# Text layers: the residual sum between VectorE's two reciprocals in three items of eight, and the main keys on ScalarE behind the queries

**Trace summary.** How to read it: one execution, slowest core, us unless ns; L and a number is a source line. 1 busy time by engine, 2 the same in 40 slices (tenths; PEclk the granted TensorE clock), 3 DMA queues, 4 the chain that set the end, 5 groups by cost and what they waited for, 6 DMA issues and landing times.

```text
span 1928.8 us, 66079 instructions
## 1 busy us (share of the span) xinstructions
PE 1812.8 (94%) x24670; PEld 1352.1 (70%) x24670; DVE 1458.5 (76%) x3742; ACT 1333.9 (69%) x3003; POOL 1344.5 (70%) x1766
## 2 busy tenths in 40 slices
PE   5799999999999999999999999968899999999988
PEld 3677777777777777777777777735566666666666
DVE  4788888888888888888888887646666656665642
ACT  2487778777887777877777776136676767677752
POOL 6788888888888888888888887625555545554443
PEclk8799999999999999999999999989999999999989
DMA  7100000200002000020000010357656655565520
GB/s 238 44 28 17 19 18 20 73 17 19 17 20 74 17 20 19 17 74 18 19 20 17 17 31 27 122 159 198 172 149 154 163 148 151 153 164 148 140 61 17
DMA packets 114854, 144.57 MB, mean 75 GB/s; under 512 B 10033, under 2 KB 102475, under 8 KB 110145
## 3 DMA queue, kind: packets, MB, share of 16 engines
q1 hardware_dynamic: 113342, 137.89, 25.9%
q0 software_dynamic: 1200, 2.46, 0.4%
HBM read 66.88 MB, written 54.51 MB: 63 GB/s over the span
## 4 chain that ended last, share of the span: by engine, by line
PE 64%; DVE 17%; issue 10%; POOL 4%; ACT 3%; DMA 2%; SPq 2%; DVEq 0%; POOLq 0%; ACTq 0%
PE bank L1240 11%; PE bank L1317 6%; PE bank L1631 4%; PE bank L1149 4%; PE bank L1320 4%; DVE rden L1903 3%; DVE rden L1902 3%; PE bank L1159 3%; PE bank L1620 2%; DVE ej L2043 2%; PE bank L1571 2%; PE bank L1639 2%; PE bank L1523 2%; PE bank L1355 2%; PE bank L1623 2%
## 5 line engine op out<-in xcount | busy, mean ns | idle before, releaser
L681 POOL TENSOR_TENSOR sc_all<-sc_all,ext_all 77x924 f32<-77x924 f32 x160 | 316.5, 1978 | 28.8 <-DVE sc_all L1837 21.3
L936 ACT ACTIVATE pv_all<-bank 77x462 f32<-77x462 f32 x320 | 159.0, 548 | 165.5 <-PE bank L1159 164.8
L1240 PE MATMUL bank<-wc,gel 128*128 128x192 f32 (+1 forms) x1200 | 219.3, 333 | 25.8 <-DVE r L1855 22.2
L1837 DVE TENSOR_TENSOR sc_all<-bank,cst 77x924 f32<-77x924 f32 x160 | 178.3, 1114 | 70.8 <-PE bank L1149 68.8
L1015 ACT ACTIVATE ej<-ej,mn 128x159 f32<-128x159 f32 x480 | 198.3, 418 | 45.3 <-DVE mn L2043 45.1
L1240 PEld LDWEIGHTS bank<-wc,gel 128*128 128x128 f32 (+1 forms) x1200 | 192.5, 186 | 43.1 <-issue 38.8
L686 POOL TENSOR_TENSOR sc_all<-sc_all,mx 77x924 f32<-77x924 f32 x100 | 173.0, 1730 | 32.4 <-DVE mx L1842 32.3
L1842 DVE TENSOR_REDUCE mx<-sc_all 77x12 f32<-77x924 f32 x160 | 176.1, 1101 | 6.0 <-POOL sc_all L681 5.9
L1159 PEld LDWEIGHTS bank<-cst,sc_all 77*77 77x77 f32 x1920 | 158.4, 150 | 15.1 <-issue 9.9
L1159 PE MATMUL bank<-cst,sc_all 77*77 77x77 f32 x1920 | 161.3, 234 | 7.2 <-DVE sc_all L1837 7.1
L930 ACT ACTIVATE sc_all<-sc_all 77x924 f32<-77x924 f32 x160 | 156.0, 975 | 1.3
(11 more groups left out here) (191 smaller groups left out, 4904.9 us busy)
## 6 DMA issues: line engine op xcount, KB each, us to landing
pos_in<-pos_scratch SPq DMA_DIRECT2D x32, 954.0 KB, 5.6
pos_scratch<-pv_all SPq DMA_DIRECT2D x64, 285.0 KB, 4.6
pos_scratch<-pos_odd SPq DMA_DIRECT2D x64, 285.0 KB, 4.4
pv_all<-v_out SPq DMA_DIRECT2D x80, 115.5 KB
pos_scratch<-at_all SPq DMA_DIRECT2D x64, 142.5 KB, 3.4
pos_in<-pos_scratch SPq DMA_DIRECT2D x32, 238.5 KB, 6.0
row<-in_rows SPq DMA_DIRECT2D x5, 672.0 KB, 5.2
pat<-in_patches SPq DMA_DIRECT2D x21, 153.0 KB
```

The costliest lines, as they stand in the source:

```text
L681: nc.gpsimd.tensor_tensor(sc[:, k, :, :], sc[:, k, :, :], e.broadcast_to([TXT, NH, TXT]), ALU.add).then_inc(biased.sem, 1)
L1240: last = mm(bank[7][0:m, 0:D], gel[:, c, cols], wc2[:, l % 2, c * D:(c + 1) * D], start=(c == 0), stop=(c == MH - 1))
L1837: V.tensor_tensor(dst, src, msk, ALU.mult).then_inc(masked.sem, 1)
```

**Starting point.**

- median of 3 runs: 1932.43 us (1928.85 to 1933.06)
- profiled execution, its own time: 1930.59 us
- span of the profile: 1928.8 us
- TensorE matmul busy: 1812.8 us (94%)
- VectorE busy: 1458.5 us (76%)
- ScalarE busy: 1333.9 us (69%)
- GpSimd busy: 1344.5 us (70%)
- stretch 640 to 1220 us: TensorE / VectorE / ScalarE / GpSimd: 560.27 / 497.09 / 438.32 / 479.91 us

**Computes.**

```python
for i in range(N_LAYER):                       # 5 layers, D = 192, 12 heads of 16
    qkv = h @ c_attn_w[i] + c_attn_b[i]
    q, k, v = jnp.split(qkv, 3, axis=-1)
    ...
    w = w * causal + -10000.0 * (1.0 - causal)
    w = w + ext_mask
    p = jax.nn.softmax(w, axis=-1)
    a = jnp.einsum('bhqk,bhkd->bhqd', p, v)
    a = a.transpose(0, 2, 1, 3).reshape(B, S, D)
    a = a @ c_proj_w[i] + c_proj_b[i]
    n = layernorm(h + a, ln1_w[i], ln1_b[i])
    m = gelu(n @ c_fc_w[i] + c_fc_b[i]) @ mlp_proj_w[i] + mlp_proj_b[i]
    h = layernorm(n + m, ln2_w[i], ln2_b[i])
```

**Patch.** In items 0, 2 and 3 of a step the residual sum of the projection is done by VectorE between the two reciprocals of `attend`, and `first_norm` starts from the statistics; in the other items the sum stays where it was. The main keys, which VectorE put out from bank 6, are put out by ScalarE as an activation behind the queries, in items 1 and 5, without waits of their own.

```diff
+SUM_FIRST = (0, 2, 3)
...
+        def summed_first(s, j):
+
+            for i in SUM_FIRST:
+                lag, tile = PROJECT_AT[i]
+                if tile == j:
+                    return 0 <= G * (s - lag) + i - 3 < G * STEPS
+            return False
...
+            def keys(s, half):
+                l, cols = s // GROUPS, slice(half * HT, (half + 1) * HT)
+                nc.scalar.activation(k_main[:, cols], bank[6][:, 0:HT], ACT.Identity, bias=wa[:, l % 2, A_COL + 2:A_COL + 3]
+                                     ).then_inc(k_sb.sem, 1)
+
...
                     if i == 1 and is_group(t):
                         queries(t, 1)
+                        keys(t, 1)
                         last_queries(t, 1)
...
                     if i == 5 and is_group(t + 1):
                         queries(t + 1, 0)
+                        keys(t + 1, 0)
...
-            def first_norm(s, j):
-                m, l, k = tile_rows(j), s // GROUPS, (NTL * s + j) % 2
+            def first_sum(s, j):
+                m = tile_rows(j)
                 need(dve, pj_ps, s, j + 1)
                 need(dve, hb_ok, s, j + 1)
                 need(dve, u1_ok, s, j)
                 V.tensor_tensor(r1[0:m, :], bank[7][0:m, 0:D], hb[0:m, j, :], ALU.add).then_inc(r1_ok.sem, 1)
+
+            def first_norm(s, j):
+                m, l, k = tile_rows(j), s // GROUPS, (NTL * s + j) % 2
+                if not summed_first(s, j):
+                    first_sum(s, j)
                 need(dve, r1_ok, s, j + 1)
...
-            def keys(s, half):
-                l, cols = s // GROUPS, slice(half * HT, (half + 1) * HT)
-                need(dve, qk_ps, s, half + 1)
-                need(dve, s_ps, s - 1, 4 * (half + 1))
-                V.tensor_scalar(k_main[:, cols], bank[6][:, 0:HT], wa[:, l % 2, A_COL + 2:A_COL + 3], None,
-                                ALU.add).then_inc(k_sb.sem, 1)
-
...
                 V.reciprocal(rden[:, 0:TXT], pe_out[:, 2 * TXT:3 * TXT]).then_inc(rden_ok.sem, 1)
+                step = (n + 3) % G
+                if step in SUM_FIRST:
+                    lag, j = PROJECT_AT[step]
+                    project = (n + 3) // G + lag
+                    if is_group(project):
+                        first_sum(project, j)
                 V.reciprocal(rden[64:128, TXT:2 * TXT], pe_out[0:64, TXT:2 * TXT]).then_inc(rden_ok.sem, 1)
...
-                    if i == 1 and is_group(t):
-                        keys(t, 1)
-                    if i == 5 and is_group(t + 1):
-                        keys(t + 1, 0)
```

**After the run.** Run time stayed within half a per cent, down by 0.37%.

The change took the kernel from 1929.55 us (median of 10 runs) to 1922.57 us (1919.78 to 1927.36, 10 runs): 7.0 us less, a ratio of 0.9963 with a 95% interval of 0.9951 to 0.9974. The forecast was 1914, reckoned from 1932.4, which was the median of the first three of the ten runs before: a gain of 18.4 us from there, and of 15.6 from the median of all ten.

The account below looks back on a forecast made before the run. The prediction took TensorE to set the text phase's pace: 1932.4 less the 22.2 us wait for the residual sum is 1910.2, with some 4 us taken back for waits elsewhere, 1914 us; range 1906 to 1925.

Parts of the forecast that it names:

- the wait for the sum would go: Second MLP product (L1240) waiting for VectorE's residual sum (L1855): 22.2 us in 56 waits, nearly all to go.
- the wait is then gained in all three items, 0, 2 and 3: Text phase, items holding 60 of the 100 MLP products: 1932.4 - 22.2 = 1910.2 us if all is gained.
- some 4 us given back: Waits appearing elsewhere once TensorE is quicker: some 4 us taken back, giving 1914 us.
- scores, statistics and ScalarE's copies: Places named for new waits once TensorE is quicker: scores, pools of statistics, ScalarE's copies; some 4 us.
- TensorE sets the pace: Text phase: TensorE busy nearly throughout, its largest wait for another engine 22.2 us.
- no value product stands in the items with an early sum: Items 0, 2 and 3: second reciprocal and product into at_all move back 0.35 us; no value product there waits for at_all.
- the keys would cost and bring next to nothing: Keys: 21 us off VectorE, nobody seen waiting; at most 24 us onto ScalarE, mostly idle stretches, little reaching the end.

**Why the prediction was right in its direction and wrong in its size.**

The main cause: of the eight items of each step, items 2 to 4 have VectorE as a second limit as tight as TensorE, and moving its residual sum forward takes no work from it. TensorE's wait for the residual sum went, 22.2 to 1.1 us, but two thirds of what that freed came back in item 4, where TensorE then waited for VectorE's mask, attention output and last keys. With the sum moved in item 0 alone and the keys left on VectorE the kernel took 1923.07 us, against 1922.57 with the whole change and 1929.6 before: all of the gain that can be measured is item 0's. With the whole change and 0.88 us of VectorE's work left out of item 3 it took 1904.60 us, while the same omission from the kernel before gave 1929.55, no change.

- **That the wait for the sum would go** was right. The sum runs as soon as the first reciprocal and the projection are done (in one item 3 at 685.97, 0.42 us after the projection's last matmul ends at 685.55), and the MLP product starts unhindered.
- **That the wait is then gained in all three items, 0, 2 and 3, with some 4 us given back** was the step that failed: the 4 us were mis-sized, and the place where they would be lost was another. Items 0, 2 and 3 became 0.44, 0.57 and 0.47 us shorter, by estimate 20 x 1.48 = 30 us over the 20 steps, more than the 22.2 us that were forecast; item 4 became 1.04 us longer, by estimate 21 us in place of the 4. The prediction named scores, statistics and ScalarE's copies as the places where waits might appear; they appeared at the transposes and the value product of item 4, which wait for VectorE.
- **That TensorE sets the pace** fits items 5 to 7, where VectorE idles ahead of its mask of the scores and waits for them (0.94, 0.63 and 0.99 us on average before), and was wrong for items 2 to 4. VectorE does not pause from the mask of item 2 to that of item 4, 15.37 us before and 15.38 after, though its busy share of the whole span is only 76%. The prediction looked at VectorE inside one item, and not at whether it ever paused between one item and the next. The rows for that were in the trace before: the masks of items 3 and 4 have no idle time ahead of them, that of item 2 has 1.08 us.
- **That no value product stands in the items with an early sum** was right and beside the point: the lateness is carried on by VectorE into the next item, which has one.
- **That the keys would cost and bring next to nothing** was right. With the keys moved alone the kernel took 1928.87 us, ratio 1.0002. They leave VectorE in items 1 and 5; after these it idled ahead of its next mask in any case (1.08 and 0.63 us on average before). That on ScalarE their 0.512 us each fall into time in which it waited for matmuls is read from the trace and was not tried by itself: 47.9 us of such idle time stand ahead of the queries after the change, 38.8 before.

Item 0 gains because VectorE has slack behind it, as the traces have it: after the change its mask in item 1 begins 0.98 us behind the scores (0.72 before), and it is idle again before item 2 (1.25 us on average with the keys moved, 0.84 with them left). The masks of items 0 and 1 have no idle time ahead of them either, before or after; so a missing pause alone does not tell that a gain is lost, but where the next pause comes does.

The Trainium skill says, in "Perfetto Trace Analysis", Optimization Strategy, that a kernel can have several regimes in which the most-contended engine differs. The trace agrees so far that VectorE comes level with TensorE for two items and falls behind it again: busy time of the engines (PE, PEld, DVE, ACT, POOL, after start:end and length; then granted clock, DMA share and GB/s) of the kernel before, from the mask of item 2 to that of item 4 and from there to that of item 5:

```profile
679.91:695.28 15.37, 14.48 (x226) 11.78 (x225) 14.75 (x29) 12.71 (x21) 11.13 (x15) 1.00 0.06 17
695.28:703.86 8.58, 8.42 (x122) 6.67 (x121) 6.40 (x13) 5.88 (x11) 7.65 (x11) 1.00 0.05 16
```

In the first stretch VectorE is busy for 96% (14.75 of 15.37, the rest short gaps between instructions) and TensorE's matmuls for 94%; in the second VectorE has 75% and TensorE 98%. The ends of the matmuls are modelled in the profile, so the two points between 96 and 94 decide nothing; that VectorE has no pause in the first stretch does.

**What to carry to other kernels.**

Moving an instruction forward on an engine frees who waits for it, but the engine's own next deadline stays: follow that engine from the moved instruction to its next idle time, and count the gain only where that idle time comes before another engine needs it. A wait of the busiest engine is worth something only if the engine waited for isn't a second limit in the same stretch; where two engines are level, work has to be taken away from the one and the wait from the other. Early sums and a shorter VectorE in item 3 gave 25 us together, 7 and 0 apart; the 7 are item 0's, so in items 2 to 4 the two gave 18 us together and nothing apart.

**What was not expected of the hardware.**

In this kernel the recorded wait of TensorE understates what its removal gains. Item 0 had 4.1 us of recorded waits for the sum (22.2 less the 18.1 that remain when only item 0 is changed), but the kernel became 6.5 us faster (1929.59 to 1923.07) and item 0 by 0.44 us a step, 7.5 us over 17 steps. The idle time of the weight loads ahead of the same product, which the page of the profile puts down to issue, shows more of it (before, with the sum moved in item 0 alone, and with the whole change; after the bar busy us, mean ns, and the idle us before them with the part of issue):

```profile
L1240 PEld LDWEIGHTS bank<-wc,gel 128*128 128x128 f32 (+1 forms) x1200 | 192.5, 186 | 43.1 <-issue 38.8
L1249 PEld LDWEIGHTS bank<-wc,gel 128*128 128x128 f32 (+1 forms) x1200 | 193.3, 187 | 35.6 <-issue 31.1
L1256 PEld LDWEIGHTS bank<-wc,gel 128*128 128x128 f32 (+1 forms) x1200 | 194.1, 188 | 12.7 <-issue 8.2
```

The part of issue fell by 7.7 us with item 0 alone, and by 30.6 us with the whole change, which is near the 30 us by which items 0, 2 and 3 are estimated to have shrunk. That these idle weight loads are the same wait was not tried by itself.
